# The down stage's first loads issued during the last up products, with gated products kept in runs of 4 KB

## What was changed

The loads of the first weight block, of the first `hr` tile and of the first `acc` tile are issued during the last two up steps, each behind a count of up products (`s_prod`); `hr` of group 1 is loaded after the last up product into a place of its own (`hrx`). The tiles of SBUF are laid out anew so that these places are read early in the up stage's last steps; `dc1`, `dc3` and `de` become the up stage's `c1`, `c3` and `ee`. `s_updone` goes. `hid` changes its layout: each store of 512 KB replaces four of 128 KB and writes 4 KB runs, and each load of `hr` reads 1 KB runs. VectorE makes the pair of sums for group 0 inside the last up step; at the first group of each weight block it makes `de` ahead of `t`, and the next group's pair after `e7`. The core of the diff:

```diff
-    d_hid = nc.dram_tensor("hid", [2, 8, 4, 128, 16, 128], BF16, kind="Internal").ap()
+    d_hid = nc.dram_tensor("hid", [2, 2, 16, 128, 4, 512], BF16, kind="Internal").ap()
     d_w2c = nc.dram_tensor("w2c", [2, 2, 4, 128, 32, 256], BF16, kind="Internal").ap()
...
+        yc1c.append(A(nc.sbuf_tensor("yc1c6", [128, 8, 512], F16)))
+        wcmb[1] = A(nc.sbuf_tensor("wcmb1", [128, 5, 8 * 128], BF16))
         c1 = A(nc.sbuf_tensor("c1", [128, 512], F32))
         c3 = A(nc.sbuf_tensor("c3", [128, 512], F32))
         ee = A(nc.sbuf_tensor("ee", [128, 512], F32))
-        yc1c.append(A(nc.sbuf_tensor("yc1c6", [128, 8, 512], F16)))
-        wcmb[1] = A(nc.sbuf_tensor("wcmb1", [128, 5, 8 * 128], BF16))
-        w2l = [A(nc.sbuf_tensor("w2l0", [128, 2048], BF16)), None]
-        A(nc.sbuf_tensor("pad_u1", [128, 512], F32))
         wraw = [None, A(nc.sbuf_tensor("wraw1", [128, 2, 16 * 128], BF16))]
         w2l[1] = A(nc.sbuf_tensor("w2l1", [128, 2048], BF16))
         w2x = [None, A(nc.sbuf_tensor("w2x1", [128, 64, 32], BF16))]
...
+        hst = [A(nc.sbuf_tensor(f"hst{i}", [128, 4, 4, 128], BF16)) for i in range(2)]
         wraw[0] = A(nc.sbuf_tensor("wraw0", [128, 2, 16 * 128], BF16))
...
-                    zx = [SZX.enter_context(nc.sbuf_tensor(f"zx{n}", [128, 2, 1024], F32)) for n in range(2)]
-            wt.append(A(nc.sbuf_tensor(f"wt{i}", [128, 32, 16, 16], BF16)))
-        hr = [A(nc.sbuf_tensor(f"hr{i}", [128, 4, 16 * 128], BF16)) for i in range(2)]
-        hc = A(nc.sbuf_tensor("hc", [128, 5, 16 * 128], BF16))
+        wt = [None] * 8
+        wt[2] = A(nc.sbuf_tensor("wt2", [128, 32, 16, 16], BF16))
+        wt[0] = A(nc.sbuf_tensor("wt0", [128, 32, 16, 16], BF16))
+        hcp = A(nc.sbuf_tensor("hcp", [128, 2, 16 * 128], BF16))
+        wt[1] = A(nc.sbuf_tensor("wt1", [128, 32, 16, 16], BF16))
+        with ExitStack() as SZX:
+            zx = [SZX.enter_context(nc.sbuf_tensor(f"zx{n}", [128, 2, 1024], F32)) for n in range(2)]
+        for i in (3, 4, 5, 7):
+            wt[i] = A(nc.sbuf_tensor(f"wt{i}", [128, 32, 16, 16], BF16))
+        with ExitStack() as SHX:
+            hrx = SHX.enter_context(nc.sbuf_tensor("hrx", [128, 16, 4, 128], BF16))
+        wt[6] = A(nc.sbuf_tensor("wt6", [128, 32, 16, 16], BF16))
+        A(nc.sbuf_tensor("pad_d0", [128, 2048], F32))
+        hc0 = A(nc.sbuf_tensor("hc0", [128, 16 * 128], BF16))
+        hc3 = A(nc.sbuf_tensor("hc3", [128, 16 * 128], BF16))
+        hr = [A(nc.sbuf_tensor(f"hr{i}", [128, 16, 4, 128], BF16)) for i in range(2)]
         acc = [A(nc.sbuf_tensor(f"acc{i}", [128, 2, 2, 512], F32)) for i in range(2)]
-        dc1 = A(nc.sbuf_tensor("dc1", [128, 512], F32))
-        dc3 = A(nc.sbuf_tensor("dc3", [128, 512], F32))
-        de = A(nc.sbuf_tensor("de", [128, 512], F32))
+        hc4 = A(nc.sbuf_tensor("hc4", [128, 16 * 128], BF16))
+        hc = [hc0[:], hcp[:, 0], hcp[:, 1], hc3[:], hc4[:]]
+        dc1, dc3, de = c1, c3, ee
         stat = A(nc.sbuf_tensor("stat", [128, 16, 4, 6], F32))
         mv = A(nc.sbuf_tensor("mv", [128, 2, 2], F32))
         lnv = A(nc.sbuf_tensor("lnv", [128, 4, 2], F32))
...
+
+        def hrb(g):
+            return hrx if g == 1 else hr[g % 2]
+
+        def hr_ready(g):
+
+            if g == 1:
+                return s_hrx, 16
+            return s_hr[g % 2], 16 * (g // 2 + 1 if g % 2 == 0 else g // 2)
 
         def zi(n):
...
-                    mm = t.matmul(bank.rearrange("p (s d) -> p s d", d=16), lhs[:, c * 128:(c + 1) * 128],
+                    mm = t.matmul(bank.rearrange("p (s d) -> p s d", d=16), lhs[:, c, :],
                                   tile[:, :, c, :], start=(first and c == 0),
                                   stop=(last and c == 15), skip_group_check=True)
                 mm.then_inc(s_dprod, 1)
 
-            t.wait_ge(s_updone, 1)
             for g in range(32):
                 w, tau = g // 8, g % 8
                 bA, bB, bC, bD = up[g % 2]
                 sl = wslot[w]
-                t.wait_ge(s_hr[g % 2], 16 * (g // 2 + 1))
-                if g >= 2:
+                t.wait_ge(*hr_ready(g))
...
-                dproduct(bC, hr[g % 2][:, 0, :], wt[sl["q2"]], True, False)
+                dproduct(bC, hrb(g)[:, :, 0, :], wt[sl["q2"]], True, False)
                 if tau == 0:
                     t.wait_ge(s_wtl["s1"], 16 * (w + 1))
                 t.wait_ge(s_hc, 4 * g + 1)
-                dproduct(bD, hc[:, 2, :], wt[sl["s1"]], True, False)
+                dproduct(bD, hc[2].rearrange("p (c k) -> p c k", k=128), wt[sl["s1"]], True, False)
                 if tau == 0:
                     t.wait_ge(s_wtl["d2"], 16 * (w + 1))
...
+            def hc_pair(g):
+                v.wait_ge(*hr_ready(g))
+                if g >= 1:
+                    v.wait_ge(s_dprod, 7 * (g - 1) + 3)
+                h = hrb(g)
+                v.tensor_tensor(hcp.rearrange("p b (c k) -> p b c k", k=128),
+                                h[:, :, 0:2, :].rearrange("p c b k -> p b c k"),
+                                h[:, :, 2:4, :].rearrange("p c b k -> p b c k"), ALU.add).then_inc(s_hc, 1)
+
+            def hc_one(g, dst, a, b, op, idx):
+                if g >= 1:
+                    v.wait_ge(s_dprod, 7 * (g - 1) + idx)
+                h = hrb(g)
+                v.tensor_tensor(hc[dst].rearrange("p (c k) -> p c k", k=128), h[:, :, a, :], h[:, :, b, :], op).then_inc(s_hc, 1)
+
...
+                    v.wait_ge(s_prod, 889)
+                    hc_pair(0)
                 v.wait_ge(s_prod, 7 * q + 7)
                 v.wait_ge(s_silup, silup_count(q))
...
-                    v.tensor_tensor(ho[:, 1, :], sv[:, 1, :], bC[:], ALU.mult)
+                    v.tensor_tensor(ho[:, :, 1, :], tk(sv[:, 1, :]), tk(bC[:]), ALU.mult)
...
-                v.bn_stats(stat[:, tile, dp * 2 + blk, :], acc[g % 2][:, tok, blk, :]).then_inc(s_bn, 1)
-
...
             hc_one(0, 4, 2, 3, ALU.subtract, 7)
@@ -901,11 +927,13 @@
                 w, tau = g // 8, g % 8
                 bA, bB, bC, bD = up[g % 2]
                 z = acc[g % 2]
+                v.wait_ge(s_dprod, 7 * g + 2)
+                v.wait_ge(s_dc3, g + 1)
+                if g == 0:
+                    v.wait_ge(s_ca1, 128)
+                v.tensor_tensor(de[:], dc3[:], bD[:], ALU.subtract).then_inc(s_de, 1)
                 if tau == 0:
                     derive_t(w)
-                v.wait_ge(s_dprod, 7 * g + 2)
-                v.wait_ge(s_dc3, g + 1)
-                v.tensor_tensor(de[:], dc3[:], bD[:], ALU.subtract).then_inc(s_de, 1)
                 v.wait_ge(s_acc[g % 2], 32 * (g // 2 + 1))
                 v.wait_ge(s_de, g + 1)
                 v.tensor_tensor(z[:, 0, 0, :], z[:, 0, 0, :], de[:], ALU.add).then_inc(s_z11, 1)
@@ -916,7 +944,7 @@
                 v.tensor_tensor(z[:, 0, 1, :], z[:, 0, 1, :], bC[:], ALU.add).then_inc(s_z12, 1)
                 v.wait_ge(s_z11, 3 * g + 1)
                 v.tensor_tensor(z[:, 0, 0, :], z[:, 0, 0, :], bC[:], ALU.subtract).then_inc(s_z11, 1)
-                if g + 1 < 32:
+                if g + 1 < 32 and tau != 0:
                     hc_pair(g + 1)
                 v.wait_ge(s_dprod, 7 * g + 4)
                 v.tensor_tensor(z[:, 1, 0, :], z[:, 1, 0, :], bD[:], ALU.add).then_inc(s_z21, 1)
@@ -924,6 +952,7 @@
                 v.tensor_tensor(z[:, 0, 0, :], z[:, 0, 0, :], bD[:], ALU.add).then_inc(s_z11, 1)
                 if tau == 0:
                     derive_e(w, "e7", "q1", 3)
+                    hc_pair(g + 1)
                 v.wait_ge(s_dc1, g + 1)
                 v.wait_ge(s_z22, 3 * g + 1)
                 v.tensor_tensor(z[:, 1, 1, :], z[:, 1, 1, :], dc1[:], ALU.add).then_inc(s_z22, 1)
...
@@ -1182,7 +1214,7 @@
 
             g.wait_ge(s_xqb, 16)
             w_load(0)
-            g.wait_ge(s_y1w[2], 16 * (z_round(13) + 1))
+            g.wait_ge(s_wope, 62)
...
@@ -1216,8 +1248,11 @@
                 for tok in range(2):
                     g.dma_start(out=zx[tau % 2][:, tok], in_=rows(d_zz, twin, tok)).then_inc(s_zx[tau % 2], 16)
 
-            g.wait_ge(s_updone, 1)
+            for i in range(3):
+                g.wait_ge(s_y1w[i], 16 * (z_round(13 + (i + 1) % 3) + 1))
+            g.wait_ge(s_prod, 882)
             acc_load(0)
+            g.wait_ge(s_hst, 64)
             acc_load(1)
...
             def hr_load(g_):
                 kh, tau = (0, 0, 1, 1)[g_ // 8], g_ % 8
-                sp.dma_start(out=hr[g_ % 2].rearrange("p b k -> p b k"),
-                             in_=d_hid[kh, tau].rearrange("b p c k -> p b (c k)")).then_inc(s_hr[g_ % 2], 16)
-
-            sp.wait_ge(s_w2st, 32 * 64)
-            sp.wait_ge(s_hid[0], 2048)
-            sp.wait_ge(s_hid[1], 2048).then_inc(s_updone, 1)
-            wt_load(0, "q2")
-            hr_load(0)
-            wt_load(0, "s1")
-            wt_load(0, "d2")
-            wt_load(0, "q1")
-            hr_load(1)
-            wt_load(1, "q2")
```

(100 more changed lines are left out.)

## The computation

```python
x = _layernorm(x + attn(x, Ws, Wa, Wo, bo))        # x: 4 x 4096 x 2048
up_gate = einsum('bsd,hd->bsh', x, W1)             # h = 8192
up_lin  = einsum('bsd,hd->bsh', x, W3)
hidden  = fwht(silu(up_gate) * up_lin)             # along h, scaled by 1/sqrt(8192)
x = _layernorm(x + einsum('bsh,dh->bsd', hidden, W2))
```

## Where the time went without the edit

| what | value |
|---|---|
| time, median of 3 runs | 3265.62 us (3260.58 to 3289.34) |
| the profiled execution's own time | 3241.32 us |
| span of its slowest core (core 5) | 3239.8 us |
| spans of the eight cores | 3211.5 to 3239.8 us |
| mean granted TensorE clock of the cores | 0.977 to 0.980 |
| TensorE busy (matmuls) | 3042.1 us, 94% of the span |
| VectorE busy | 2045.2 us, 63% |
| chain that ended last | PE 87%, DMA 7%, DVE 3%, issue 2%, ACT 1% |
| idle before `up0a<-wt,hc` in the down stage | 16.5 us, ended by DVE wt L874 |
| loads `hr<-hid` | 32 of 2048 KB, median 10.4 us from issue to landing |
| loads `wt<-w2c` | 16 of 2048 KB, median 23.6 us |
| stores `hid<-hst` | 256 of 128 KB, median 3.2 us |

### One profiled run, no edit

One profiled execution on the slowest core, in us unless ns is written; L12 is line 12 of the kernel. 1 busy time (PEld: TensorE's weight loads), 2 busy tenths in 40 slices (PEclk: granted clock), 3 DMA queues, 4 the chain that ended last, 5 costly groups with the idle time before them and its releaser, 6 DMA issues.

```text
span 3239.8 us, 42212 instructions; the slowest of 8 cores (3211.5 to 3239.8 us)
## 1 busy us (share of the span) xinstructions
PE 3042.1 (94%) x14560; PEld 1396.8 (43%) x14560; DVE 2045.2 (63%) x3202; ACT 705.1 (22%) x1044; POOL 258.5 (8%) x367
## 2 busy tenths in 40 slices
PE   5999979998999999999999999999949989999997
PEld 2444434443444444444444444444414434444443
DVE  1332317666787777877778777787735454566664
ACT  1222213323222222222222222222200000000122
POOL 1000021320000000000000000000000001000111
PEclk9999989999999999999999999999979999999999
DMA  9962383554455554555545555455475584755985
GB/s 160 175 106 51 66 170 137 182 163 104 92 105 101 109 115 93 105 100 110 115 93 105 100 109 116 93 105 100 90 224 178 172 244 172 242 195 171 257 261 182
DMA packets 281632, 450.73 MB, mean 139 GB/s; under 512 B 144976, under 2 KB 210640, under 8 KB 264400
## 3 DMA queue, kind: packets, MB, share of 16 engines
q0 software_dynamic: 49968, 228.71, 34.6%
q1 hardware_dynamic: 231456, 219.32, 22.0%
HBM read 458.56 MB, written 134.22 MB: 183 GB/s over the span
## 4 chain that ended last, share of the span: by engine, by line
PE 87%; DMA 7%; DVE 3%; issue 2%; ACT 1%; POOL 0%; SPq 0%; DVEq 0%; ACTq 0%; POOLq 0%
PE up0a L487 7%; PE up1d L487 7%; PE up1c L487 7%; PE up1a L487 7%; PE up0c L487 7%; PE up0d L487 7%; PE up0a L547 4%; PE up1c L547 3%; PE up1b L487 3%; PE up0b L487 3%; PE up1d L547 3%; PE up0d L547 3%; PE up1a L547 3%; PE up0c L547 3%; DMA wt<-w2c 2%
## 5 line engine op out<-in xcount | busy, mean ns | idle before, releaser
L731 DVE TENSOR_TENSOR w2y<-w2x 128x1024 bf16<-128x1024 bf16 x372 | 254.8, 685 | 0.0
L487 PE MATMUL up0a<-yc,wcmb 128*128 128x512 f16 x1024 | 241.8, 379 | 12.8 <-issue 12.8
L487 PE MATMUL up1a<-yc1c,wcmb 128*128 128x512 f16 x1024 | 242.9, 380 | 2.1 <-DVE yc1c L711 2.1
L835 DVE TENSOR_TENSOR ee<-ee,up0d 128x512 f32<-128x512 f32 x64 | 44.0, 688 | 207.5 <-ACT silu L1093 118.0
L731 DVE TENSOR_TENSOR w2x<-w2y 128x1024 bf16<-128x1024 bf16 x248 | 165.2, 687 | 6.5
L487 PEld LDWEIGHTS up0a<-yc,wcmb 128*128 128x128 bf16 x1024 | 97.9, 98 | 140.9 <-issue 29.2
L487 PEld LDWEIGHTS up1a<-yc1c,wcmb 128*128 128x128 bf16 x1024 | 100.3, 98 | 123.5 <-issue 3.3
L1039 ACT ACTIVATE w2x<-up0b 128x512 bf16<-128x512 f32 x124 | 73.7, 594 | 364.4 <-PE up0b L500 352.8
L1039 ACT ACTIVATE w2x<-up1b 128x512 bf16<-128x512 f32 x124 | 73.7, 594 | 345.6 <-PE up1b L500 345.6
L547 PE MATMUL up0a<-wt,hc 128*128 128x512 bf16 x512 | 124.1, 399 | 16.5 <-DVE wt L874 16.5
L487 PE MATMUL up1d<-yc1r,wcmb 128*128 128x512 f16 x512 | 122.5, 383 | 0.0
(11 more groups left out here) (216 smaller groups left out, 5320.7 us busy)
## 6 DMA issues: line engine op xcount, KB each, us to landing
hr<-hid SPq DMA_DIRECT2D x32, 2048.0 KB, 10.4
wraw<-w1tp POOLq DMA_DIRECT2D x32, 1024.0 KB, 9.0
wraw<-w3tp POOLq DMA_DIRECT2D x32, 1024.0 KB, 8.8
hid<-hst SPq DMA_DIRECT2D x256, 128.0 KB, 3.2
wt<-w2c SPq DMA_DIRECT2D x16, 2048.0 KB, 23.6
w2l<-w2s POOLq DMA_DIRECT2D x62, 512.0 KB, 8.1
w2c<-w2o SPq DMA_DIRECT2D x124, 256.0 KB, 8.2
zz<-acc POOLq DMA_DIRECT2D x48, 512.0 KB, 4.5
```

What stands on the lines that cost most here:

```text
L487: mm = t.matmul(bank[:], wt[:, k * 128:(k + 1) * 128], yc[tg][ysel][:, k, :], start=(first and k == 0), stop=(last and k == 7), skip_group ...
L731: v.tensor_tensor(dst[:, :, n % 2, :], src[:, :, 0, :], src[:, :, 1, :], ALU.add if n % 2 == 0 else ALU.subtract).then_inc(s_w2dve, 1)
L835: v.tensor_tensor(ee[:], ee[:], bD[:], ALU.add).then_inc(s_g, 1)
```

## Expected

The prediction took transfers to bound the kernel where the change acts, then VectorE once `hr` lands. 30 us less and 5 us back were put at net about 28 us, giving 3238 us, range 3220 to 3256.

## On the chip

Run time went down by 1.6%.

The changed kernel took 3213.68 us (median of 4 executions, fastest 3202.51) against 3263.10 us for the kernel before on the same chip: a ratio of 0.9844, 95% interval 0.9812 to 0.9877, so 1.6% faster.

A forecast was written before the change was run, and what follows sets the result against it.

The forecast's parts named there:

- The main cause of the gain: Between the up stage and group 1 of the down stage: earlier first weight loads start group 1 30 us sooner.
- The steps within: Group 0: `hr` lands at 2375, VectorE then needs near 29 us, a last product 3.5 to 6, group 1 near 2409.
- the 24 us that the prediction names: End of the up stage: the first weight loads start about 24 us earlier, during the last 14 up products.
- The failed step: Three later weight blocks: `t` derived behind `de` makes the third derived tile some 2 us later each time, 5 us back.
- The sign that the prediction gave to `t`: Three later weight blocks: deriving `t` behind `de` was claimed as a loss, 5 us in all.
- The rival: Down stage: 1 KB runs make 30 later `hr` loads outlast their lead by 2 us, 60 us back, 3298 us; slower by over 1%: 0.06.
- its own terms, 30 less 5: Group 1 begins 30 us sooner; 5 us come back in the three later weight blocks; net stated as about 28 us.

## Looking back

### Why the prediction was wrong

**The main cause of the gain was named.** The kernel before left 73 us (mean of the cores) between its last up product and group 1 of the down stage, 24 of them work. The prediction said that the earlier loads would cut this by 30 us, from 75.7 on the slowest core to 45. It fell to 44.6 us on the mean, by 28 us. With only the time of issue undone (the first loads held until the last up product, and the first pair of sums put behind VectorE's last work of the up stage), and the new places, layout and order kept, it was 71.4 us again and the kernel took 23 us more. The steps within held as well: `hr` was expected 11 us behind the last up product and landed 9 to 16 us behind it; after that VectorE was expected to need 29 us and a last product of up to 6, and on core 4 group 1 started 33 us after `hr`. The loads moved by more than the 24 us that the prediction names: in the kernel before they started 9 us behind the last up product, in the changed one 20 us ahead of it.

**The failed step: the three later weight blocks.** At the first group of each block the change moves two things in VectorE's program: the derived tile `t` goes behind `de`, a small sum that the fourth product waits for, and the pair of sums for the next group goes behind the third derived tile, which the last product waits for. The prediction reckoned that `t` behind `de` would make the third derived tile 2 us later in each, 5 us lost in all, and put the move of the pair at nothing. The stretch behind group 1 became 9 us shorter on the mean of the cores, and 12 us on the four slowest cores of each kernel (780.2 to 767.8 us), which set the time. The 2 us fit VectorE's own times (4.4 us for `t`, less 2.3 us for the pair), but what the pair waits for is left out. It is made from `hr` of the next group, which is issued behind three weight tiles. The prediction counted on `hr` being asked for over 20 us ahead of its use; in the kernel before the load at each change of block took 24 to 35 us to land, against a median of 10.4 us over all. There the pair stood ahead of the third derived tile, so TensorE's last product of the group waited, by way of VectorE, for an `hr` tile that it does not use. The trace of the kernel before had this already. Its chain on core 5, at the change to block 3, shows the load, the pair (L882) behind it and the derived tile (L874) behind both:

```profile
3007.98 30.54 DMA hr<-hid
...
3038.69 0.06 DVE hc L882
...
3042.09 4.43 DVE wt L874
3046.52 0.35 issue
3046.87 4.98 PE up0a L547 x16
```

With the old order put back in blocks 1 to 3 the kernel lost 20 us of its gain (ratio 0.9934 against 0.9867); with only the pair put back, the ratio was 0.9940; with only `t` put back, 0.9860, no difference that can be measured. The sign that the prediction gave to `t` is borne out on the mean of the cores, at 8 to 10 us in place of 5 (the stretch behind group 1 took 758 us with `t` ahead, 766 to 768 behind), but the slowest core did not gain from it.

The Trainium skill, in "DMA: Bandwidth & Descriptors", section "Rules for kernel authors", advises to issue a DMA early, compute, and wait on its semaphore late. Both halves of this result agree with it: the early issue (23 us) and the late wait (20 us). The same page of the Trainium skill, section "Queues, rings and completion order", says that on each DMA engine descriptors are consumed in ring order. The records fit this: as second of the loads the first `hr` landed 28.4 us behind its issue (2373.3 to 2401.7 on core 5 of the kernel before), as fourth, with all of them held until the last up product, 39.7 us (2362.5 to 2402.1 on core 6).

**The rival did not come.** The prediction's way to the other side was that 1 KB runs make the later loads of `hr` outlast their lead. Their median is 10.6 us against 10.4, and with the old layout alone put back the kernel took 3199.2 us against 3200.7. The three loads at the changes of block do land later with the 1 KB runs (28 to 35 us behind their issue on the mean of the cores, against 27 to 33 with the old layout), but with the pair behind the third derived tile this cost no time that can be measured.

**The size.** The prediction had 28 us in all; its own terms, 30 less 5, make 25, and nothing accounts for the other 3. The medians were 49 us apart on the first chip. On a second chip, with less scatter in the kernel before, it was 42.4 us (3243.1 to 3200.7). There the two parts that were taken away singly, 23 and 20 us, add up to 43 us, and so to the whole. Taken off the 3265.62 us from which the prediction started, 42.4 us would give 3223 us, inside its range: that the time came out below the range is in part scatter of the kernel before, whose runs on the first chip took 3241 to 3289 us. What that scatter was is not in the records. In the profiled executions the two stretches together became 37 us shorter on the mean of the cores, but the up stage 5 us longer, and the slowest core gained 28.7 us.

With the old order the changed kernel's down stage is 784 us, 9 us longer than that of the kernel before with the same order in those blocks. The traces show where: the three loads of `hr` land 3.7, 2.8 and 3.0 us later there, and the first groups of the blocks are 9.3 us longer in all. That the 1 KB runs are a part of it is likely from the figures above, but old order and old layout were not run together.

### What to carry to other kernels

Before an operation is moved within an in-order engine, ask what each operation ahead of the critical one waits for, not only how long it runs: here a sum that waited for a late load held up the derived tile behind it. A load moved earlier may gain only as far as its place among the others issued with it allows (here, started 9 us sooner but fourth in place of second, it landed no sooner), so list the order of the loads and the time each is needed. To tell such parts apart, undo the time of issue, the order and the layout one at a time: here two of them were worth some 20 us each and the third nothing.

### What the runs showed of the hardware

A wait of TensorE can cost more than its length. The rows are from core 5 of the kernel before, around TensorE's wait of 5.0 us for the derived tile at the change to block 2; the columns are the window, its length, TensorE's busy time, the granted clock as a share of full speed, the DMA share and GB/s:

```profile
2830.00:2837.70 7.70, 7.70 (x36) 1.00 0.99 386
2842.70:2849.00 6.30, 6.30 (x17) 0.56 0.64 261
2849.00:2856.00 7.00, 7.00 (x34) 1.00 0.38 152
```

The product behind the wait ran at a mean granted clock of 0.56, most of it at the lower of the two levels (1.2 GHz), and took 6.35 us in place of the 3.45 of a product at full clock: another 2.9 us on top of the 5.0.

The stores of `hid` in runs of 4 KB took away 76,802 of 281,632 DMA packets, and the up stage did not become shorter for it.

A short-run load can hold up the engine that issues the next one. In the changed kernel, with `hr` read in 1 KB runs, SyncE's next issue behind the first `hr` (the load of `q1`) took 18 to 20 us on every core and ended as the third weight tile landed. With the old layout, and `hr` read in 4 KB runs, that issue took 0.3 to 0.8 us, and the third store of `hid` behind it was held for 18 to 24 us instead; the kernel took 3199.2 us against 3200.7.
